# Splitting the projection loop of a transformer layer: all V products first, then all G products

**Trace summary.** One profiled execution on the slowest core, in us unless ns is written; L12 is line 12 of the kernel. 1 busy time (PEld: TensorE's weight loads), 2 busy tenths in 40 slices (PEclk: granted clock), 3 DMA queues, 4 the chain that ended last, 5 costly groups with the idle time before them and its releaser, 6 DMA issues.

```text
span 1717.5 us, 16474 instructions; the slowest of 8 cores (1696.5 to 1717.5 us)
## 1 busy us (share of the span) xinstructions
PE 1057.5 (62%) x4632; PEld 435.9 (25%) x4632; DVE 681.4 (40%) x1639; ACT 672.4 (39%) x1467; POOL 130.9 (8%) x216
## 2 busy tenths in 40 slices
PE   0066666656555555565556787888688868877800
PEld 0022222222222222222222333333233323323300
DVE  1311111111555555555553102079405950494098
ACT  1323333333466666666665553054304540341000
POOL 1022211110000000000000010111011101110100
PEclk9976666688555555555556999999799989999955
DMA  9977765552000000000002344444544444444301
GB/s 182 217 110 123 123 123 134 123 129 67 1 1 1 1 1 1 1 1 1 1 1 86 120 126 137 133 135 135 172 123 134 160 139 143 123 154 153 110 21 52
DMA packets 78908, 158.69 MB, mean 92 GB/s; under 512 B 38627, under 2 KB 38884, under 8 KB 78820
## 3 DMA queue, kind: packets, MB, share of 16 engines
q0 software_dynamic: 63824, 106.97, 26.2%
q1 hardware_dynamic: 14996, 50.68, 8.9%
HBM read 147.15 MB, written 33.55 MB: 105 GB/s over the span
## 4 chain that ended last, share of the span: by engine, by line
PE 39%; DVE 21%; DMA 16%; ACT 12%; issue 11%; DVEq 1%; SPq 0%; ACTq 0%; POOLq 0%
PE psY L832 8%; DMA wpb<-wprojC 7%; PE psY L794 6%; PE psG L318 5%; PE psV L380 5%; DMA wfcb<-wfcC 5%; ACT PT L583 4%; PE psPV L597 4%; DMA xpair<-xin 4%; DVE memb L871 3%; PE psPT L574 3%; DVE t1b L868 3%; PE psD L474 2%; ACT ebf L523 2%; DVE accb L879 2%
## 5 line engine op out<-in xcount | busy, mean ns | idle before, releaser
L794 PE MATMUL psY<-x2nT,wfcb 128*128 128x512 bf16 x1024 | 235.2, 387 | 52.1 <-DMA wfcb<-wfcC 50.8
L832 PE MATMUL psY<-wpb,h_sb 128*128 128x512 bf16 x1024 | 235.4, 387 | 42.5 <-DMA wpb<-wprojC 41.8
L597 PE MATMUL psPV<-PT,v_sb 128*64 128x128 bf16 x512 | 104.0, 307 | 110.7 <-ACT PT L583 110.7
L480 DVE SCALAR_TENSOR_TENSOR C<-psD,maskA_sb 128x256 f32<-128x256 f32 x240 | 100.9, 421 | 153.1 <-PE psD L474 150.1
L523 ACT ACTIVATE ebf<-C,fit 128x256 f32<-128x256 f32 x256 | 151.4, 591 | 2.5 <-DVE em L562 0.6
L574 PE MATMUL psPT<-ident_sb,em 128*128 128x128 bf16 x512 | 97.9, 295 | 86.6 <-DVE em L562 84.9
L794 PEld LDWEIGHTS psY<-x2nT,wfcb 128*128 128x128 bf16 x1024 | 98.5, 99 | 188.0 <-issue 82.9
L832 PEld LDWEIGHTS psY<-wpb,h_sb 128*128 128x128 bf16 x1024 | 98.6, 99 | 178.0 <-issue 74.4
L337 DVE TENSOR_REDUCE rqv_sb<-gsq 128x16 f32<-128x1024 bf16 x16 | 19.5, 1220 | 287.5 <-ACT gsq L330 287.5
L860 DVE TENSOR_SCALAR spkA<-y 128x1024 f32<-128x1024 f32 x16 | 11.2, 699 | 279.3 <-ACT y L850 278.1
L803 ACT ACTIVATE frb<-psY 128x512 f32<-128x512 f32 x128 | 76.6, 599 | 115.4 <-PE psY L794 115.3
(11 more groups left out here) (99 smaller groups left out, 1196.4 us busy)
## 6 DMA issues: line engine op xcount, KB each, us to landing
wfcb<-wfcC POOLq DMA_DIRECT2D x64, 512.0 KB, 4.2
wpb<-wprojC POOLq DMA_DIRECT2D x64, 512.0 KB, 3.9
xa<-xin SPq DMA_DIRECT2D x32, 512.0 KB, 4.4
wstg<-wfcT POOLq DMA_DIRECT2D x32, 256.0 KB, 5.3
xpair<-xin SPq DMA_DIRECT2D x8, 1024.0 KB, 12.0
wfcC<-wstg POOLq DMA_DIRECT2D x16, 512.0 KB, 3.0
wstg<-wprojT POOLq DMA_DIRECT2D x16, 512.0 KB, 5.3
wprojC<-wstg POOLq DMA_DIRECT2D x16, 512.0 KB, 3.2
```

Of the source, the lines that this page charges most:

```text
L480: msk=(mask0_sb if qt == 0 else maskA_sb): h.scalar_tensor_tensor(C_sb[hb][:, 256 * qt:256 * qt + 256], psD[qb][:], 1.0, msk[:], ALU.mult, ...
L597: mpv = b.op("T", lambda h, h_i=h_i, hp=hp, qt=qt, q4=q4, pb=pb, half=half: h.matmul(psPV[pb][hp:hp + 64, 128 * (q4 % 2):128 * (q4 % 2) + ...
L794: mmt = b.op("T", lambda h, f=f, fp=fp, k=k, gi=gi: h.matmul(psY[f % 2][:], wfcb[fp % 2][:, 1024 * (f % 2) + 128 * k:1024 * (f % 2) + 128 ...
L832: last = b.op("T", lambda h, f=f, f2=f2, tti=tti, nh=nh, pj=pj: h.matmul(psY[pj][:], h_sb[:, 512 * f + 128 * tti:512 * f + 128 * tti + 128 ...
```

**Timings so far.**

- time, median of 3 runs: 1717.22 us (1708.2 to 1720.21)
- profiled execution: 1718.53 us
- its span, slowest core (core 4): 1717.5 us
- spans of the 8 cores: 1696.5 to 1717.5 us
- TensorE busy: 1057.5 us (62%)
- VectorE busy: 681.4 us (40%)
- ScalarE busy: 672.4 us (39%)
- granted TensorE clock, core 4: 0.755 of full
- first and last V matmul start: 101.5 and 431.7 us

**Reference program.**

```python
def attn(x, Wg, bg, Wv, bv, Wo, bo):
    g = x @ Wg.T + bg
    v = x @ Wv.T + bv
    g = g.reshape(b, t, H, HD).transpose(0, 2, 1, 3)
    v = v.reshape(b, t, H, HD).transpose(0, 2, 1, 3)
    attn = _genetic_fitness(g)   # g.g / (|g||g|), masked window, weighted, softmax
    out = jnp.einsum('bhij,bhjd->bhid', attn, v)
    out = out.transpose(0, 2, 1, 3).reshape(b, t, d)
    return out @ Wo.T + bo
...
x = x + attn(layernorm(x), Wg, bg, Wv, bv, Wo, bo)
x = x + ffn(layernorm(x), W_fc, W_proj)   # square(relu(.)), then 5 spiking steps
```

**Patch.** The body of the projection loop is split. The first loop now holds, for each of the 16 tiles, the scaling, the transposes to x1T and the V product with its eviction. The G product, the head norms and the transposes of ghat move to a second loop over the 16 tiles, behind the first. No operation is added or left out, and no buffer changes.

```diff
     psV_free = [None, None]
-    g_toks = []
-    tok_g = None
     tok_v = None
     for t in range(NT):
...
         x1T_toks.append(evs[-1])
         tok_x1T = evs[-1]
-        tt = t
+        for nh in range(2):
+            vi = (t * 2 + nh) % 2
+            mmt = None
+            for k in range(NC):
+                mmt = b.op("T", lambda h, vi=vi, tt=t, nh=nh, k=k: h.matmul(
+                    psV[vi][:], x1T[:, 2048 * k + 128 * tt:2048 * k + 128 * tt + 128],
+                    wvT_sb[:, 1024 * k + 512 * nh:1024 * k + 512 * nh + 512],
+                    start=(k == 0), stop=(k == NC - 1)),
+                    waits=[tok_wv, x1T_toks[t], psV_free[vi]])
+            ev = b.op("S", lambda h, vi=vi, tt=t, nh=nh: h.activation(
+                v_sb[:, 1024 * (tt + 1) + 512 * nh:1024 * (tt + 1) + 512 * nh + 512],
+                psV[vi][:], AF.Identity), waits=[mmt, tok_vpad])
+            psV_free[vi] = ev
+            tok_v = ev
+
...
+    g_toks = []
+    tok_g = None
+    for tt in range(NT):
         ev2 = []
...
         g_toks.append(evs[-1])
         tok_g = evs[-1]
-        for nh in range(2):
-            vi = (tt * 2 + nh) % 2
-            mmt = None
-            for k in range(NC):
-                mmt = b.op("T", lambda h, vi=vi, tt=tt, nh=nh, k=k: h.matmul(
...
```

More of the change, by code:

```diff
@@ L311, in build_core @@
         tok_x1T = evs[-1]
-        tt = t
+        for nh in range(2):
[12 more added lines that the diff above has]
+            tok_v = ev
+    psG_free = [None, None]
+    gtk_free = [None, None]
+    gsq_free = [None, None]
+    rqx_free = [None, None]
+    ghat_free = [None, None]
+    g_toks = []
+    tok_g = None
+    for tt in range(NT):
         ev2 = []
```

**After the run.** The kernel now needs 0.64% more time.

The kernel after the change took 1725.65 us (median of 34 runs, 1715.83 to 1768.17), the one before 1715.0 us beside it (35 runs, 1704.63 to 1749.02). The ratio is 1.0064, with a 95% interval of 1.0044 to 1.0084. It is slower, by little and clearly. Some executions of either kernel fall into a slower state, in which the cores of one die show a lower granted clock; the ratio and its interval leave them out. The profiled execution has a span of 1722.6 us on its slowest core, core 7; the eight cores lie between 1710.5 and 1722.6 us, where those of before lay between 1696.5 and 1717.5 us.

What follows compares the result with a forecast made beforehand. It took the first stage, up to about 434 us, as bound by TensorE's in-order queue and its waits on ScalarE and VectorE. Waits stay at 209 us and clock shifts cancel to about 0: 1716 us, range 1702 to 1729 us.

Steps and rivals of the forecast that it cites:

- nothing is removed: TensorE's waits in the projection loops: x1n, x1T and ghat keep 16 each, summing to the same 209 us.
- V in G's place saves about 0.3 us: Matmul clock per tile: V behind the short gaps gains about 0.3 us, G behind ghat loses as much; about 0 over 16.
- The loss case: First loop: V never leaves the slow pace, 7.1 us a tile; 16 us lost, 1733 us.
- The gain case: First loop, with only 2 us and 1 us holes, stays at the high clock; time about 1695 us.
- a cap on a gain: End of the stage: weight staging, last write issued at 406.99 us, would cap the 26 us gain near 23 us.

**Why the prediction was right or wrong.**

The prediction was 1716 us, no change, between 1702 and 1729 us. The time lay in the range, at 1725.65 us, and within 1% of before. But it moved clear of its interval, by 0.64%, to a side for which the prediction had only a case 7 us further out. That it stayed in the range is partly luck. The two loops of core 7 took 21.3 us longer than its fused loop (351.0 against 329.7 us), while the time rose by 10.65 us; the reasons stand below.

**The main cause.** TensorE gets a lower clock in the loop of V alone. In the V loop the matmuls run almost wholly at the low clock (0.50 of full over all but the end of the product), because two pauses per tile take the high clock away and it comes back only when the product is nearly done. V took 6.56 us per tile there (core 7), where it had taken 4.88 in the last tiles of the fused loop. Over the stage V's busy time rose from 86.3 to 103.6 us on this core and G's from 78.0 to 81.9, while the waits stayed the same. With the pauses of the V loop filled with matmuls whose results nobody reads, the granted clock was 1.00 from 95 to 190 us, V fell to 3.61 us and the kernel from a ratio of 1.0064 to one of 0.9995 against the kernel before. With all pauses filled in both kernels, a tile costs 17.35 us split and 17.35 us fused on the cores at full clock: the order of the work costs nothing per tile once the clock is the same.

**Right: nothing is removed.** The prediction held that V never filled the wait for ghat and that all 48 waits (for x1n, x1T and ghat, 16 each) would stay. They did: 78.0 us for ghat after the change, 77.8 before on the same core, and 29.7 us for x1n beyond the first wait, 29.5 before.

**Wrong: "V in G's place saves about 0.3 us".** This was the failed step. It took the duration that G had behind the short pauses, 5.82 us, for what V would have there, and let G in V's place cost as much as V gained. V took 6.56 us instead, and G 5.12 us on average (81.9 us over 16 tiles) instead of 6.14. Both durations came from one tile of one core; the V product of the tile before it on that core took 5.22 us. Above all, what precedes the pauses had changed too. In the fused loop the whole tile of 20 to 22 us, with 16 V and 18 G matmuls in it, was the unit that repeated. On core 7 its clock was low when V began (0.50, 408.8 to 410.5 us), full by V's end (1.00, 412.0 to 413.7 us), and still full through the two short pauses in the same place of a tile (1.00, 393.4 to 396.8 us), so V's second half and the start of G used it. In a loop of V alone the unit is one product and two pauses, and it fell into step with the clock at a bad phase: 10.24 us per tile, high clock from 165.9 to 169.3 us, of which TensorE used 1.15 us. With one more ScalarE instruction per tile, a pause of 0.51 us more left the period at 10.24 us and shortened V to 5.84 us. The duration of a product under a switching clock belongs to the cycle that it stands in, and doesn't travel with the place or with the pause before it.

**Its two side cases.** The loss case, V always at the low clock (7.1 us a tile, 16 us, 1733 us), was near the mechanism: V took 6.56 us. The gain case, the high clock held through holes of 2 and 1 us, did occur, on core 5 alone and for two tiles of 7.29 and 7.28 us with V at 3.61 us, before this core also fell into the 10.24 us period. The Trainium skill, "TensorE: Matmul & The Clock Gate", section "A second HAM failure mode: psum-queue depth-cycling", says that idle bits between groups of matmuls, if they come often enough, keep the clock switching between its two rates. The trace agrees, with pauses of 1.97 and 1.10 us.

**Missed: the core that was read.** All rows came from core 4, which ran the middle of the loop at 22.4 and 22.0 us per tile. Core 5 did too; the other six ran at 20.48 us, or at 19.78, 20.12 and 21.54 in turn, which is 20.48 on average. The granted clock shows why core 4 can't stand for them: in the high stretches of this part it was 0.81 and not 1.00 (core 4, 269.95 to 272.10 us, during the G matmuls that took 2.27 us; core 5, 260 to 262 us). From about 337 us on it was 1.00 on both (core 4, 339.7 to 344.0 us; core 5, 337 to 342 us), and one tile later both ran at 20.4 to 20.5 us, as the others did. So the uneven cores go with a third level of the clock and not with the program; that this level caused the longer tiles fits the trace and was not tried on its own. Against the settled 20.48 us the split costs 22.19 - 20.48 = 1.71 us a tile; on core 7 the whole came to 21.3 us, since the first tiles of either loop ran off the settled pace. On cores 4 and 5 it costs V 8.5 to 16.4 us and gives G back 9. In the profiled executions the end of the stage moved from 434.0 to 440.5 us for the slowest core, and from 422.5 to 437.1 us on average over the cores.

**Missed: the staging as a cushion.** The prediction used the weight staging only as a cap on a gain. On five of the eight cores it already set the end of the stage before: TensorE was done and waited for it, 3.5 to 8.8 us. On core 7 the loop's last work ended 24.7 us later (413.70 to 438.36 us), of which 3.4 are a later start of this core; the wait of 7.5 us turned into one of 2.1 us, and the stage ended 19.3 us later. With the pauses of the V loop filled the staging set the stage's end on all eight cores, and the staging itself came later: its last write was issued at 408.13 to 441.16 us, against 404.42 to 413.23 us in the changed kernel. Why it moved stays open.

Taken together: the settled tile lost 1.7 us to the clock, the staging waits gave back 1.4 to 6.7 us of the loss over the stage on the five cores that had them (3.5 to 8.8 us before, 2.1 us of idle time after), and cores 4 and 5, which had been slow before, lost least. The spans of the eight cores rose from 1707.0 to 1718.6 us on average, 11.5 us, which is near the 10.65 us between the two medians; slowest core against slowest core, the profiled pair shows only 5.1 us. Where the rest of the 14.6 us by which the stage's average end moved went, in the stages behind it, was not followed.

**What to carry to other kernels.**

Before splitting or fusing a loop in which TensorE pauses, write down for the new loop one whole period of busy and idle stretches, and ask where in it the high clock would be granted; durations from the old loop can't be used as they stand (5.82 us forecast for V, 6.56 measured). Read such a loop on all cores, and the granted clock of the core that a price is taken from, since the cores can sit in different periods and at different clock levels with the same code (22.4 us at 0.81 and 20.48 us at 1.00 here), and look for waits at the stage's end that hide a loss or will swallow a gain. Filling the pauses with matmuls whose results nobody reads, and comparing both forms with them, separates what the clock costs from what the order costs.

**What the runs showed of the hardware.**

- A loop can lock to the clock's switching. Once settled, the V loop took 10.24 us per tile on every core (within 0.02 us; after one tile of 10.51 us, four from 10.10 up), with a pause of 1.97 us and with one of 2.48 us. The fused loop settled at 20.48 us per tile, or at that on average, on most cores, twice that number.
- The same code on the same core took 7.28 and 10.24 us per V tile, with the same pauses (core 5 of the changed kernel). The granted clock was 1.00 from 94.7 to 109.3 us, over the short tiles, and 0.67 from 190.0 to 200.2 us, over a long one.
- There is a granted clock between the two levels. In the fused kernel with all pauses filled, 200 to 300 us, cores 0, 4, 6 and 7 in this order (stretch and length in us; busy us and count of TensorE, its weight loads, VectorE, ScalarE and GpSimd; granted clock, DMA share, GB/s):

```profile
200.00:300.00 100.00, 92.87 (x476) 40.16 (x475) 15.01 (x18) 40.45 (x75) 17.08 (x24) 1.00 0.63 131
...
200.00:300.00 100.00, 92.39 (x469) 40.43 (x478) 15.64 (x18) 41.49 (x76) 17.39 (x24) 1.00 0.62 124
...
200.00:300.00 100.00, 98.45 (x424) 40.27 (x422) 13.03 (x15) 37.07 (x68) 16.88 (x24) 0.81 0.63 127
...
200.00:300.00 100.00, 98.45 (x423) 40.34 (x422) 13.02 (x15) 36.92 (x68) 15.95 (x22) 0.81 0.64 116
```

  At 0.81 the V product takes 4.38 us instead of 3.62 and the tile 19.40 instead of 17.35. Nothing in the program differs between these cores. The Trainium skill, "TensorE: Matmul & The Clock Gate", Part 1, describes a peak-current limit that takes a whole die to 13/16 of the clock (0.8125) once three of its cores run dense matmuls. The level agrees. The whole die doesn't: core 4 stands on the same die at 1.00, and so does core 5, with tiles of 17.35 us too. In the kernel before it was the other way round: cores 4 and 5 had 0.81 in their high stretches up to about 337 us, and eight matmuls took 2.27 us there, while cores 6 and 7 had 1.00 (272.0 to 280.0 us) and 1.90 us for eight matmuls. What picks the cores stays open.
